# A third buffer for the overflow rows, and later transposes of the experts' rows, in an f32-split mixture-of-experts kernel

### Which function is being tuned?

```python
# x: (2, 2048, 512) f32, so 4096 tokens; H = 2048; two experts
out  = einsum('bsi,io->bso', x * ys[:, None, :], weight) * d[:, None, :]   # modulated projection
xf   = out.reshape(-1, D)
top1 = argmax(softmax(xf @ gate_w.T))                                      # one expert for each token
h    = relu(einsum('end,edh->enh', masked, w1) + b1[:, None, :])           # masked: rows of the other expert are zero
routing_output = (einsum('enh,ehd->end', h, w2) + b2[:, None, :]).sum(axis=0)
shared = relu(xf @ sw1 + sb1) @ sw2 + sb2
return x + routing_output + shared
```

### What was edited?

The overflow tiles go through a ring of three buffers, 6, 6 and 4 of them ahead of the gathers of blocks 4, 5 and 6, with other counts of `up_mm` that each waits for. The transposes of a block of the experts move: parts 0 and 1 from the start of the third group of the block before to its middle and its end, parts 2 and 3 from there into the fourth group, behind the first low part. The first high part now waits for two transposes of its block instead of four, for all blocks; `x_sum_of` waits for four as before.

```diff
+SORT_RING = 3
-SORT_WAITS = (*(10 * PER_GROUP + 5 * k for k in range(6)), *(14 * PER_GROUP + 8 + 4 * k for k in range(5)),
-              *(18 * PER_GROUP + 8 + 3 * k for k in range(5)))
-SORT_BEFORE = {BLOCKS - 1: (0, 6), BLOCKS: (6, 11), BLOCKS + 1: (11, 16), BLOCKS + 2: (16, 16)}
+SORT_WAITS = (*(10 * PER_GROUP + 3 * k for k in range(6)), *(14 * PER_GROUP + 8 + 3 * k for k in range(6)),
+              *(18 * PER_GROUP + 4 + 2 * k for k in range(4)))
+SORT_BEFORE = {BLOCKS - 1: (0, 6), BLOCKS: (6, 12), BLOCKS + 1: (12, 16), BLOCKS + 2: (16, 16)}
...
-        sorted_rows = [at(kb, f"sorted_rows{i}", [D]) for i, kb in enumerate((210, 212))]
+        sorted_rows = [at(kb, f"sorted_rows{i}", [D]) for i, kb in enumerate((210, 212, 214))]
...
             def sort_in(k):
-                i, u = k % 2, NT + k
+                i, u = k % SORT_RING, NT + k
                 pool.wait_ge(up_mm, SORT_WAITS[k])
-                wait(pool, sorted_out[i], DMA * (k // 2))
+                wait(pool, sorted_out[i], DMA * (k // SORT_RING))
...
             def sort_out(k):
-                i = k % 2
-                pool.wait_ge(sorted_in[i], DMA * (k // 2 + 1))
+                i = k % SORT_RING
+                pool.wait_ge(sorted_in[i], DMA * (k // SORT_RING + 1))
...
             def block_hi(s, c):
-                act.wait_ge(x_flip, FLIPS * (s + 1))
+                act.wait_ge(x_flip, FLIPS * s + (2 if c == 0 else FLIPS))
...
                 if g == 2 and s < UPS - 1:
-                    for i in range(FLIPS if s < BLOCKS - 1 else 2):
+                    for i in range(FLIPS if s < BLOCKS - 1 else 0):
                         flip(s + 1, i)
                 if more:
                     block_lo(s + 1, 0)
+                    if s >= BLOCKS - 1:
+                        flip(s + 1, 2)
+                        flip(s + 1, 3)
                     x_sum_of(s + 1, 0)
...
                 if g == 2 and BLOCKS - 1 <= s < UPS - 1:
-                    flip(s + 1, 2)
+                    flip(s + 1, 0)
...
                 if g == 2 and BLOCKS - 1 <= s < UPS - 1:
-                    flip(s + 1, 3)
+                    flip(s + 1, 1)
```

More of the change, by code:

```diff
@@ L429, in build @@
         rows_sorted = xr_in[0:FLIPS]
-        sorts_of = [SPILL_TILES // 2] * 2 + [0] * 2
+        sorts_of = [len(range(i, SPILL_TILES, SORT_RING)) for i in range(SORT_RING)] + [0]
         def xr_count(u):
@@ L816, in _ @@
                 pool.wait_ge(tab_ready, 2 + q)
-            for i in range(2):
+            for i in range(SORT_RING):
                 pool.memset(sorted_rows[i][:], 0.0).then_inc(tab_ready, 1)
-            pool.wait_ge(tab_ready, 1 + QD + 2)
+            pool.wait_ge(tab_ready, 1 + QD + SORT_RING)
             xf_rows = xf_dram.rearrange("(t q) f -> t (q f)", q=QD)
             def sort_in(k):
-                i, u = k % 2, NT + k
+                i, u = k % SORT_RING, NT + k
                 pool.wait_ge(up_mm, SORT_WAITS[k])
-                wait(pool, sorted_out[i], DMA * (k // 2))
+                wait(pool, sorted_out[i], DMA * (k // SORT_RING))
                 pool.indirect_dma_start(sorted_rows[i][:], None, xf_rows, bass.IndirectOffsetOnAxis(tab[:, u:u + 1], 0),
@@ L1128, in _ @@
                     if u == LOOSE_UP[0] and not spilled:
-                        for i in range(2):
-                            act.wait_ge(sorted_out[i], DMA * SPILL_TILES // 2)
+                        for i in range(SORT_RING):
+                            act.wait_ge(sorted_out[i], DMA * sorts_of[i])
                         act.wait_ge(pick_ready, 1)
```

### What did one profiled run look like?

How to read it: one execution, slowest core, us unless ns; L and a number is a source line. 1 busy time by engine, 2 the same in 40 slices (tenths; PEclk the granted TensorE clock), 3 DMA queues, 4 the chain that set the end, 5 groups by cost and what they waited for, 6 DMA issues and landing times.

```text
span 1398.7 us, 17144 instructions
## 1 busy us (share of the span) xinstructions
PE 1380.6 (99%) x6086; PEld 1140.5 (82%) x6086; DVE 904.7 (65%) x1313; ACT 643.7 (46%) x930; POOL 360.0 (26%) x327
## 2 busy tenths in 40 slices
PE   9999999999999989999999999999999999999997
PEld 8888888888877778888888888888888888888886
DVE  7988967767786636766567868776876334333331
ACT  4456644545456546665666444444544222222220
POOL 0000005445737544350000000010001233156543
PEclk9999999999999999999999999999999999999999
DMA  6967475786875446542558887889788755466653
GB/s 207 296 236 220 186 244 196 249 239 227 291 245 203 172 134 210 170 162 106 204 189 275 276 275 248 284 276 306 257 274 290 203 151 158 128 189 166 166 139 42
DMA packets 207797, 296.89 MB, mean 212 GB/s; under 512 B 53712, under 2 KB 84432, under 8 KB 207696
## 3 DMA queue, kind: packets, MB, share of 16 engines
q1 hardware_dynamic: 186192, 262.87, 57.1%
q0 software_dynamic: 20224, 30.43, 9.8%
q10 hardware_dynamic: 1296, 2.49, 0.5%
HBM read 176.08 MB, written 132.51 MB: 221 GB/s over the span
## 4 chain that ended last, share of the span: by engine, by line
PE 67%; issue 1%; DVE 1%; DMA 1%; POOL 0%; ACT 0%; POOLq 0%; ACTq 0%; DVEq 0%
PE bank L2001 25%; PE bank L1972 22%; PE bank L1896 20%; DMA sorted_scratch<-sorted_rows 1%; PE bank L1915 1%; POOL sorted_rows L828 0%; PE bank L2018 0%; PE bank L2014 0%; POOLq L167 0%; ACTq L1086 0%; DVE vb L1440 0%; ACT vb L1015 0%; DVE vt L1422 0%; DVE w_lo L1352 0%; PE bank L1925 0%
## 5 line engine op out<-in xcount | busy, mean ns | idle before, releaser
L1896 PE MATMUL bank<-xw,w_hi 128*128 128x512 f32 x1792 | 554.7, 391 | 8.6 <-ACT vb L1015 5.3
L1407 DVE TENSOR_TENSOR hl<-hin,hl 128x512 fp32r<-128x512 f32 x352 | 236.1, 687 | 263.1 <-ACT hl L991 262.3
L1896 PEld LDWEIGHTS bank<-xw,w_hi 128*128 128x128 f32 x1792 | 337.2, 189 | 80.6 <-issue 6.8
L991 ACT CAST hl<-hin 128x512 fp32r<-128x512 f32 x352 | 216.7, 621 | 386.3 <-PE bank L2001 224.3
L1896 PE MATMUL bank<-xw,w_lo 128*128 128x512 f32 x896 | 349.6, 390 | 0.0
L2001 PE MATMUL bank<-w_hi,hl 128*128 128x512 f32 x1024 | 315.6, 389 | 0.0
L1972 PE MATMUL bank<-hl,w_hi 128*128 128x512 f32 x896 | 275.8, 389 | 0.0
L2001 PEld LDWEIGHTS bank<-w_hi,hl 128*128 128x128 f32 x1024 | 192.2, 188 | 40.0
L2001 PE MATMUL bank<-w_lo,hl 128*128 128x512 f32 x512 | 199.2, 389 | 0.0
L1896 PEld LDWEIGHTS bank<-xw,w_lo 128*128 128x128 f32 x896 | 169.0, 189 | 35.1
L1972 PEld LDWEIGHTS bank<-hl,w_hi 128*128 128x128 f32 x896 | 168.2, 188 | 34.9
(11 more groups left out here) (186 smaller groups left out, 1200.4 us busy)
## 6 DMA issues: line engine op xcount, KB each, us to landing
hin<-hidden_scratch SPq DMA_DIRECT2D x112, 512.0 KB, 4.6
hidden_scratch<-vb SPq DMA_DIRECT2D x80, 512.0 KB, 4.1
hin<-expert_hidden SPq DMA_DIRECT2D x64, 512.0 KB, 4.6
expert_hidden<-vb SPq DMA_DIRECT2D x48, 512.0 KB, 3.2
hidden_scratch<-vt SPq DMA_DIRECT2D x32, 512.0 KB, 3.6
w_new<-w_shared SPq DMA_DIRECT2D x52, 256.0 KB, 5.2
ring<-x_cols SPq DMA_DIRECT2D x32, 256.0 KB, 5.3
xf_scratch<-xo SPq DMA_DIRECT2D x32, 256.0 KB, 4.8
```

What stands on the lines that cost most here:

```text
L991: nc.scalar.copy(hl[:, n % HL, 0, :], hin[:, n // 2 % LOADS, n % 2, :]).then_inc(hu_hi, 1)
L1407: nc.vector.tensor_tensor(hl[:, n % HL, 1, :], hin[:, n // 2 % LOADS, n % 2, :], hl[:, n % HL, 0, :].bitcast(F32), ALU.subtract).then_inc( ...
L1896: last = nc.tensor.matmul(up_bank(u, UP_BANK[c])[p][:], w[:, DOWN_W[c], pair, part], xw[:, c, x, k, :], start=(c in FRESH and n == 1), sto ...
```

### What were the times without the change?

| | |
|---|---|
| Median of 3 runs | 1396.66 us |
| Profiled execution: its time, its span | 1400.46 us, 1398.7 us |
| Mean granted TensorE clock | 0.996 |
| TensorE busy | 1380.6 us (99%) |
| VectorE busy | 904.7 us (65%) |
| ScalarE busy | 643.7 us (46%) |
| GpSimd busy | 360.0 us (26%) |
| Idle of TensorE before `bank` L1896 that ScalarE ended | 5.9 us, 3 waits |
| Idle of TensorE before `bank` L1896 that VectorE ended | 2.6 us, 2 waits |

### What happened to the run time?

Run time stayed within half a per cent, down by 0.41%.

The kernel with the change takes 1391.62 us (median of 7 executions, 1391.4 to 1391.93) against 1396.81 us of the kernel before (7 executions, 1395.61 to 1400.37). The ratio is 0.9959, with a 95% interval of 0.9948 to 0.9971. That is faster, by 5.2 us at the medians, where 10.1 us were forecast; the time lies just above the top of the forecast range.

What follows compares the result with a forecast made beforehand. The prediction took TensorE to set the time in the up stage. Closing the large hole (7.8 us) and the stalls at the first sorted block (2.3 us) gave 10.1 us, so 1386.6 us, range 1383.8 to 1391.5.

Steps and rivals of the forecast that it cites:

- main term: Up stage, TensorE's large hole at 488.80 to 493.90 us and the low clock behind it: gain of 7.8 us.
- The hole before group 20: Up stage, TensorE's idle at 488.80 to 493.90 us: 5.1 us, plus 3.0 us of clock, less 0.3 us, gain 7.8 us.
- ScalarE's four loads: Loads of the loose rows that ScalarE still issues at the large hole: 0.3 us of stall left for them.
- clock term: The 8.50 us behind the large hole: 25 matmuls at mean clock 0.64 instead of 5.5 us, 3.0 us lost.
- the two effects: Last overflow stage: one tile fewer saves at least 3.42 + 1.03 us, the third buffer 3.42 us; together 7.9 us or more.
- The stalls at the first sorted block: First sorted block: ScalarE waits 5.19 us for the last transpose, TensorE stands 0.60 and 1.70 us; both go, 2.3 us.
- The transposes moved into the fourth group: Four sorted blocks: some 2.5 us of VectorE ahead of its sums, given little weight as the sums start from an earlier split.
- bad case: Four sorted blocks: TensorE waits 2.5 us and loses 3 us of clock in each, about 1408 us; slower had chance 0.04.

### Why was the prediction right in its main term and wrong in its size?

The forecast was 1386.6 us, a gain of 10.1 us; measured were 1391.62 us and a gain of 5.2 us. The main cause of the gain is the overflow tiles' ring: with the ring and its counts alone, and the transposes left where they were, the kernel took 1388.94 us, 7.6 us less than before. The transposes' move then gives 2.7 us of it back.

**The hole before group 20: right in its mechanism; that the size agrees so closely is in part luck.** The forecast took 7.8 us for it: 5.1 us in which TensorE stood while ScalarE waited for the last overflow tile's store, 3.0 us of low clock behind it, less 0.3 us. The ring alone gained 7.6 us. But the 3.0 us are a reading of the execution at 1400.46 us, and a little high even there: at the 0.227 us that a matmul takes at full clock (1020 of them in 231.51 us) the 25 matmuls lost 2.8 us. In a second trace of the kernel before, at 1396.34 us, TensorE stands 5.13 and 0.18 us and loses 2.0 us to the clock, 7.3 us together; its span is 7.8 us longer than that of the ring alone, so about half a microsecond has no name. ScalarE's four loads, for which the forecast left 0.3 us, made no wait in the list with the ring alone. So a clock term 1.0 us too large stood against those smaller ones.

**Which half closes it: the forecast counted on both; the third buffer is enough.** With three buffers and still five tiles in the last stage, the transposes moved, the time stayed at 1391.68 us. With two buffers and four tiles it was 1393.06 us, with 0.9 us of hole, where two buffers and five tiles had left 3.12 us. With two buffers each gather waits for the store issued just before it to land, since that store reads the same buffer; with three the gather goes while that store is under way. The forecast added the two effects to 7.9 us against a wait of 6.84 us, which held, but it did not see that one of them was plenty. The Trainium skill, "DMA: Bandwidth & Descriptors", section "Anatomy of one DMA", says of a DMA issued from GpSimd that its fixed cost is mostly the latency of its completion. The trace of the kernel before agrees in kind: the issue of a store takes GpSimd 0.59 us, and the transfers of these tiles, gathers and stores, take 2.1 to 5.8 us from issue to landing, 3.0 at the median.

**The stalls at the first sorted block: this term was not there in the usual execution.** The forecast credited 2.3 us, from TensorE's waits of 0.60 and 1.70 us in the one trace it had. That trace was of an execution at 1400.46 us, 3.7 us above the median. There GpSimd began the gathers of that block at 342.80 us and the last transpose waited 3.49 us for its data. In the execution at 1396.34 us they began at 339.03 us, and neither wait exists. With the ring alone neither exists either, so no moved transpose is needed against them; in the changed kernel GpSimd had stood idle for 7.12 us when it began those gathers at 339.16 us, so late overflow tiles no longer push them back. The failed step is that rows of a slow execution were subtracted from a median: the profiled execution's time stood beside the median and should have warned.

**The transposes moved into the fourth group: the step that failed outright.** The forecast named them as the way to a slower kernel, then gave this little weight, because "VectorE's sums of the fourth group start from an earlier split". They do not. VectorE works in order, and the second transpose that the first split now waits for stands where the fourth stood, behind the last sums of the third group. It starts at 387.56 us after the change, against 387.80 us in the usual execution before, and ScalarE waits 1.61 us for it in both. So halving the number of transposes waited for gains nothing, and two others, 2.36 us of VectorE at 391.05 us, now stand ahead of the sums that TensorE needs. TensorE waits 1.23 us at 401 us; with the transposes put back it does not wait there. The wait near 420 us is 0.90 us against 0.25, and each of the three later sorted blocks adds about 0.4 us, 1.1 us together. That is 3.0 us between the two traces and 2.7 us in the medians. The forecast's bad case, 2.5 us and a fall of the clock in each of four blocks, had the mechanism, but the longest of these stalls was 1.23 us, and the granted clock stayed at 1.00 around all of them.

**Why TensorE stops for 0.4 us in each of the three later blocks** is read from the order of work and was not tried by itself. In the kernel after, ScalarE's last rectifier of the fourth group waits for VectorE's late sums, ScalarE then empties the bank, and TensorE's second product of the next block needs that bank. The first of the three stops can come without the move: with the ring, the transposes put back and one early overflow tile held back, TensorE stopped there for about 0.4 us too, and that kernel took 1388.67 us. So some 0.4 us of the 3.0 may be chance of an execution.

**The sum, corrected.** -7.6 us for the ring and +2.7 us for the transposes behind it are -4.9 us, where -5.2 us were measured. That is no second proof, as the 2.7 us are themselves the full change less the ring alone; the 0.3 us lie between two medians of the kernel before, 1396.81 and 1396.58 us. The halves measured apart do not add up: the transposes moved alone, without the ring, gave 1397.93 us, 1.4 us slower, which with -7.6 us would be -6.2 us. The hole behind them had taken up part of their cost and shrunk to 3.12 us.

### What carries over to other kernels?

When a profiled execution is a few microseconds above the median, ask which of its waits belong to that execution alone; a second trace of the kernel before answers it for one run. Before crediting a relaxed wait, look at which instruction of an in-order engine now satisfies it: if that instruction sits in the same place in the stream, nothing starts earlier, and whatever was moved behind it delays the rest. And a long wait further down can hide a cost ahead of it, so try each half of a change with that wait closed too.

### What did the runs show of the hardware?

The clock's loss behind a hole is not in proportion to the hole. TensorE stood 0.9 us in one kernel, and the granted clock stayed at 1.00. It stood 3.12 us in another, and the next 8.94 us had a mean clock of 0.67 and cost 2.8 us; it stood 5.13 us in one execution of the kernel before and lost 2.0 us, and 5.10 us in another execution of the same kernel and lost 2.8 us. The rows show where the two executions part. In the cheaper one the mean clock within the hole was already 0.72 and behind it 0.77; in the dearer one it was 0.94 and 0.64 (with the hole of 3.12 us, 0.86 and 0.67). Where the clock falls early in the hole, more of the slow time passes while TensorE has nothing to run. The Trainium skill, "TensorE: Matmul & The Clock Gate", Part 1, gives the clock two levels, 1.2 and 2.4 GHz, and says of a kernel's start that the number of slow matmuls differs from run to run of one and the same kernel. The two traces of the kernel before show such a difference behind a hole in mid-kernel, with 29 matmuls in 8.57 us and 25 in 8.50 us.

Closing the hole also narrowed the spread: 7 executions of the changed kernel lie within 0.6 us, and 7 of the kernel before within 4.8 us. With the transposes moved alone, two of ten executions took 1395.0 to 1395.4 us and the other eight 1397.7 to 1399.8 us. The two have a mean granted clock of 0.999 over the whole execution and the eight 0.996 to 0.998, where the changed kernel, without the hole, has 0.998 to 0.999. That points to a clock that fell little or not at all in the two faster ones, but no trace of them was taken, so it is not shown.
